# Maxima matmuls of two neighbouring heads issued together and spread by the work between them

## The chip, the cores and the metric

One Trainium2 chip. The kernel runs on 8 of its cores; cores 0 to 3 are one die, 4 to 7 the other. All cores run the same program. Cores 0 to 3 work on batch element 0, cores 4 to 7 on element 1; each computes its whole sequence through the first two layers and its own quarter of the queries in the last. The metric is the device time of the slowest core in microseconds (us).

## The reference

Four blocks one after the other on x (2 x 1024 x 288), steered by a condition vector. The first rotates x in a 64-dimensional subspace (QR and matrix exponential). The other three are transformer layers with 16 heads of 18 dimensions and a feed-forward of 1152; here they are layers 0, 1 and 2. Layer 0 has a mixture of 4 experts, layer 1 normalises queries and keys. The change is in the attention, which all three share:

```
scores = jnp.einsum('blhd,bmhd->bhlm', q * scale, k)
attn = jax.nn.softmax(scores, axis=-1)
o = jnp.einsum('bhlm,bmhd->blhd', attn, v).reshape(b, l, c)
return o @ W_proj + b_proj
```

The softmax subtracts each row's largest score. For that the kernel computes the scores twice: once with the high parts of queries and keys alone, to get the maxima, and once exactly.

## The kernel before, in words

Heads are taken four at a time (a quad, padded to 32 rows a head), so there are 4 quads. In layers 0 and 1 the 1024 queries are cut in two halves of 512, which gives 8 parts (`PARTS`); in layer 2 a core has 256 queries, which gives 4 parts. A part runs over the keys in 8 steps of 128 (`TPB`), so layers 0 and 1 have 64 steps and layer 2 has 32. In this text a step is numbered through a layer, from 0.

In step `at` TensorE issues, in three thirds: the first two heads' scores of the next step (`scores(at + 1, 0)`), the other two heads' (`scores(at + 1, 1)`), and the weighing of the values with this step's exponentials (`weigh(at)`, eight instructions for four heads). ScalarE computes the exponentials (line 899), two heads in one instruction. Scores wait for the exponentials of the step before in the same bank of `psS`; the weighing waits for the exponentials of its own step.

Between these TensorE fills in other tasks, planned in `Plan`:
- **maxima** (`max`, line 1161, in layer 2 line 1155): one matmul gives 128 tokens against 512 keys for one head. VectorE reduces it to one column (line 1034). A part of layers 0 and 1 has 32 of them, of layer 2 16. They are computed during the part before. Neighbouring ones are of heads 0, 2, 1, 3 in turn (0, 1, 2, 3 in layer 2), whose operands lie in rows 0 to 63 and 64 to 127 alternately.
- **turn** (line 1164): when a part's maxima are all reduced, VectorE combines them (line 1047), TensorE transposes them, VectorE negates them (line 1038), and SP's queue copies them as a row into the stacked queries `qr`.
- **sums** (line 1168) and **outs** (line 1086): the sums of the exponentials of a finished part, their reciprocals (VectorE, line 1040) spread over the heads, and the product (line 1043).
- **qk** and **v** (line 1092): projections of 512 tokens to queries or keys, or of 128 tokens to values, seven or eight matmuls each; ScalarE takes them out of the bank (lines 933, 942, 958, 959). **var**, **recip** and **spread** are the normalisation of queries and keys in layer 1.

Each task but recip takes the next bank of a ring: `RING = 3` banks of `psM` in the main loop (in the opening ahead of it, 4 banks of `psS` as well). `fill` first waits until the task that had this bank before has been served by VectorE or ScalarE. All engines run their instructions in order; VectorE and ScalarE serve the tasks in the order in which `Plan` lists them.

The plan before gives each maxima a step of its own choice (`shift`), at even distances over the eight steps between two turns. The other tasks stand in `beside`. A step's two lists are merged, and the merged list is cut into three equal lengths, one behind each third of the step. A step without other tasks then has one maxima behind the first scores, one behind the second, and two behind the weighing.

Of the kernel before, what the change touches and what calls it, by code (L numbers as in the profile page):

```python
# [38 lines left out]
TPB = SEQ // P  # L39
# [490 lines left out]
class Plan:  # L530
# [7 lines left out]

    def __init__(self, norm, queries):
        self.norm = norm
        self.few = queries < SEQ
        self.width = min(CH, queries)
        self.halves = queries // self.width
        self.tiles = [("q", c, self.width) for c in range(self.halves)] + [("k", c, CH) for c in range(CPB)]
        self.parts = QUADS * self.halves
        self.part_tiles = self.width // P
        self.n_max = 4 * self.part_tiles * CPB
        self.numbers, self.index, self.bank_user, self.banks = [0, 0], {}, [], []  # L550
        self.ring, self.last_in = RING + 4, {}
        p = [self.projection(n) for n in range(QUADS)]
        values = [("v", 0, t) for t in range(TPB)]
        opening = []
        for c in range(CPB):
            opening += [("xT", 0, (c, f)) for f in range(FT)] + [("xlow", 0, c)]
        cut = len(self.tiles)
        ahead = 6
        if norm:
            opening += [("bcen", 0, 0)] + p[0][:cut] + values[0:2] + p[0][cut:cut + 1] + values[2:3]  # L560
            opening += p[0][cut + 1:cut + 2] + values[3:4] + p[0][cut + 2:]
            opening += self.merge(self.maxima(0), p[1][:cut]) + values[4:ahead] + p[1][cut:cut + 2]
        elif self.few:
            ahead = TPB
            opening += p[0] + values[:4] + p[1] + values[4:] + self.merge(self.maxima(0), p[2] + p[3])
        else:
            opening += p[0] + self.merge(self.maxima(0), values[:4]) + values[4:ahead]
        lead = 5 if self.few else 3
        beside = [[] for _ in range(self.parts * TPB)]
        for t, value in enumerate(values[ahead:]):  # L570
            beside[t].append(value)
        for n in range(1, 1 if self.few else QUADS):
            start = (n - 1) * self.halves * TPB
            for i, t in enumerate(p[n]):
                if norm and n == 1:
                    if i < cut + 2:
                        continue
                    at = start + (i - cut - 2) // 2
                elif norm:
                    at = start + (i - cut - 1 if i < cut else (-1, -1, 1, 1, 2, 2)[i - cut])  # L580
                elif n == 1:
                    at = start - 1 if i < 2 else start + 2 * (i - 2)
                else:
                    at = start - 1 if i < 1 else start + (TPB - lead) * i // len(p[n])
                (beside[at] if at >= 0 else opening).append(t)
        shift = [[] for _ in range(self.parts * TPB)]
        for g in range(1, self.parts):
            seq = self.maxima(g)
            for i, t in enumerate(seq):
                ahead = lead if g > 1 else 1  # L590
                at = (g - 1) * TPB - ahead + (TPB - lead + ahead) * i // len(seq)
                (shift[at] if at >= 0 else opening).append(t)
        for g in range(self.parts):
            for kind, at in (("sums", (g + 1) * TPB + 1), ("outs", (g + 1) * TPB + 2)):
                beside += [[] for _ in range(at + 1 - len(beside))]
                beside[at].append((kind, g, 0))
        self.opening = [self.task(*t) for t in opening]
        self.ring, self.opened = RING, dict(self.last_in)
        n_steps = self.parts * TPB
        self.steps = [[self.task(*t) for t in self.merge(shift[at], beside[at])] for at in range(n_steps)]  # L600
        self.closing = [self.task(*t) for now in beside[n_steps:] for t in now]

    def projection(self, n):
# [35 lines left out]
def attention(nc, d, k, l, x, room, wqkv_in, oT, weights):  # L639
# [5 lines left out]
    plan = Plan(norm, queries)  # L645
# [11 lines left out]
    with ExitStack() as ph:  # L657
# [15 lines left out]
        v = sb("v", [P, TPB, QUADS * P])  # L673
# [24 lines left out]
        if norm:  # L698
# [5 lines left out]
            var = sb("var", [P, NT * 4 * TPC])  # L704
# [17 lines left out]
        def max_tile(e):  # L722

            pair, h = divmod(e, 4)
            return (h if few else (0, 2, 1, 3)[h]), pair // CPB, pair % CPB
# [10 lines left out]
        def bank(use):  # L736

            b = plan.banks[use][0]
            return psM[:, b, :] if b < RING else psS[:, b - RING, :]

        def after(eng, kind, n, e):

            by_act, at = plan.index[kind, n, e]
            eng.wait_ge(act_served if by_act else dve_served, at + 1)
# [335 lines left out]
        def _(pe):  # L1080
# [19 lines left out]
            def fill(task):  # L1100

                kind, n, e, at, use = task
                if use is None:
                    return
                before = plan.banks[use][1]
                if before is not None:
                    after(pe, *plan.bank_user[before])
                ps = bank(use)
                if kind == "xT":
                    c, ft = e  # L1110
# [9 lines left out]
                elif kind == "qk":  # L1120
# [4 lines left out]
                    cols, at = slice(column(n, e) * P, (column(n, e) + 1) * P), slice(c * CH, c * CH + w)  # L1125
                    terms = [(w_[:, a, cols], x_[:, a, at]) for x_, w_ in ((XH, WH), (XL, WH), (XH, WL)) for a in range(2)]
                    r = split_product(ps[:, 0:w], terms + [(W8[:, cols], X8[:, at])])
                elif kind == "v":
# [5 lines left out]
                    at, cols = slice(e * P, (e + 1) * P), slice(QK, NW)  # L1134
# [3 lines left out]
                elif kind == "var":  # L1138
                    after(pe, "qk", n, NT - 1)
                    for j in range(NT):  # L1140
                        for t in range(TPC):
                            at = 4 * (TPC * j + t)
# [4 lines left out]
                elif kind == "max":  # L1147
                    unit, half = divmod(n, HALVES)
                    h, t, c = max_tile(e)
# [41 lines left out]
            def weigh(at):  # L1191

                g, kt = divmod(at, TPB)
                if kt == 0 and g:
                    pe.wait_ge(u_ok, g)
                if g == 0:
                    after(pe, "v", 0, kt)
                pe.wait_ge(ex, 2 * at + 2)
                n = g // HALVES
                for h in range(4):  # L1200
                    r = pe.matmul(psO[HP * h:HP * (h + 1), 0:QW], v[:, kt, n * P + HP * h:n * P + HP * (h + 1)],  # L1201
                                  probs[kt % 2][:, h, :], start=(kt == 0), stop=(kt == TPB - 1))
                r.then_inc(pv, 1)
# [3 lines left out]
            for task in plan.opening:  # L1207
                fill(task)
            for pr in range(2):
                scores(0, pr)  # L1210
            for at in range(PARTS * TPB):
                step = plan.steps[at]
                cuts = [len(step) * a // 3 for a in range(4)]
                for third in range(3):
                    if third == 2:
                        weigh(at)
                    elif at + 1 < PARTS * TPB:
                        scores(at + 1, third)
                    for task in step[cuts[third]:cuts[third + 1]]:
                        fill(task)  # L1220
            for task in plan.closing:
                fill(task)
# [613 lines left out]
```

## Time and profile before

| | |
|---|---|
| median of 3 runs | 1509.64 us (1507.47 to 1533.8) |
| profiled execution | 1509.74 us |
| its span on the slowest core (core 4) | 1508.0 us |
| spans of the 8 cores | 1485.7 to 1508.0 us |
| busy on core 4: TensorE, VectorE, ScalarE, GpSimd | 1251.6, 887.3, 665.4, 272.3 us |
| attention loop with maxima, layer 0 | about 300 to 504 us of the span |
| the same, layer 1 | about 953 to 1176 us |
| the same, layer 2 | about 1402 to 1443 us |

PE is TensorE's matmuls, PEld its weight loads, DVE VectorE, ACT ScalarE, POOL GpSimd, SP the engine that issues most DMAs. L1161 is line 1161 of the kernel. PEclk is the granted TensorE clock as a share of full speed: 1.00 is 2.4 GHz, 0.50 is 1.2 GHz. A row of the timeline gives start, duration, engine, line and operation, the tiles written and read, how many like instructions in succession it stands for, and in brackets the engine's idle time before it with what ended it. A row of the list of waits gives who waited for whom, the total in us, how often, and the longest. Matmuls are pipelined: the duration of one contains the loading and draining of the array, so that two durations overlap where the starts are closer.

### The profile page before, as it was taken

The page shows a single profiled execution, that of the slowest core. Times are in us where ns is not written, and L with a number is a line of the kernel's source. Part 1 is how long each engine was busy: PE and PEld are TensorE (multiplying, and loading weights), DVE is VectorE, ACT ScalarE, POOL GpSimd, SP SyncE. Part 2 cuts the span into 40 slices and gives each one's busy share as a digit, 9 for nine tenths or more (in the row PEclk, how much of TensorE's full clock was granted, in tenths as well). Part 3 has the DMA queues.
Part 4 walks back from the last instruction along what each step waited for, and adds up shares of the span by engine and source line. Part 5 has one row for each costly group of instructions (what it writes and reads, how often), then busy time and mean ns, then how long its engine had stood idle before and what let it go on. Part 6 is the DMA issues. An engine that isn't in the chain of part 4 may idle for free. (4 is left out here: it accounts for less than half of the span.)

```text
span 1508.0 us, 20206 instructions; the slowest of 8 cores (1485.7 to 1508.0 us)
## 1 busy us (share of the span) xinstructions
PE 1251.6 (83%) x7383; PEld 793.8 (53%) x7383; DVE 887.3 (59%) x2026; ACT 665.4 (44%) x1066; POOL 272.3 (18%) x240
## 2 busy tenths in 40 slices
PE   4778877898989977889799877999999857869885
PEld 2333436544443356778689765545444346856444
DVE  4777858566768354765733556575768263462634
ACT  2333314255656723233234342566666623343463
POOL 1100105000010022560600121101010021065313
PEclk9999977799999977999899887798999978978698
DMA  7313100202202023202000002020202031002230
GB/s 201 73 37 73 37 1 8 53 16 60 50 7 53 1 103 145 83 0 83 1 0 1 1 1 56 5 53 5 52 7 51 1 110 63 1 22 48 50 109 10
DMA packets 21434, 65.26 MB, mean 43 GB/s; under 512 B 6890, under 2 KB 10946, under 8 KB 19416
## 3 DMA queue, kind: packets, MB, share of 16 engines
q1 hardware_dynamic: 19032, 60.43, 14.3%
q0 software_dynamic: 2304, 3.54, 1.0%
q8 instruction: 59, 0.97, 0.3%
q14 instruction: 39, 0.32, 0.1%
HBM read 42.54 MB, written 0.33 MB: 28 GB/s over the span
## 5 line engine op out<-in xcount | busy, mean ns | idle before, releaser
L1034 DVE TENSOR_REDUCE a_stats<-a_psM 128x1 f32<-128x512 f32 x520 | 330.6, 685 | 121.6 <-PE a_psM L1161 93.0
L899 ACT ACTIVATE a_shared<-a_psS 128x1024 f32<-128x1024 f32 (+1 forms) x320 | 285.0, 938 | 179.3 <-PE a_psS L1187 178.4
L1676 DVE TENSOR_TENSOR g_gl<-g_g,g_gh 128x512 fp32r<-128x512 f32 (+1 forms) x99 | 90.0, 913 | 181.7 <-ACT g_g L1644 181.5
L1161 PE MATMUL a_psM<-a_kh,a_qz 64*128 64x512 f32 x469 | 171.6, 491 | 15.6 <-DVE a_stats L1034 4.1
L1201 PE MATMUL a_psO<-a_shared,a_v 128*32 128x512 f32 (+1 forms) x1280 | 165.8, 592 | 0.8 <-ACT a_shared L899 0.7
L1187 PE MATMUL a_psS<-a_qr,a_kr 55*128 55x512 f32 (+1 forms) x640 | 153.3, 430 | 9.9 <-DMA a_qr<-a_mh 4.2
L1161 PEld LDWEIGHTS a_psM<-a_kh,a_qz 64*128 64x128 f32 x469 | 71.8, 196 | 152.6 <-DVE a_stats L1034 119.9
L1187 PEld LDWEIGHTS a_psS<-a_qr,a_kr 55*128 55x128 f32 x640 | 84.7, 201 | 43.0 <-ACT a_shared L899 23.9
L1643 ACT ACTIVATE g_gh<-g_psU,f_b1e 128x512 fp32r<-128x512 f32 (+1 forms) x63 | 41.5, 659 | 122.2 <-PE g_psU L1705 122.2
L1720 PE MATMUL g_psA<-f_W2H,g_gh 128*128 128x288 f32 x234 | 71.5, 306 | 16.3 <-DVE g_gl L1676 10.1
L449 PE MATMUL r_psR<-r_A,r_sel 128*128 128x288 f32 (+42 forms) x128 | 44.1, 427 | 45.5 <-DVE r_A L355 38.1
L278 ACT ACTIVATE r_scr<-r_psR 64x288 f32<-64x288 f32 (+31 forms) x64 | 24.4, 382 | 120.0 <-PE r_psR L449 120.0
L1720 PE MATMUL g_psA<-f_W2L,g_gh 128*128 128x288 f32 x234 | 70.7, 302 | 0.0
L1720 PE MATMUL g_psA<-f_W2H,g_gl 128*128 128x288 f32 x234 | 70.5, 301 | 0.0
L458 PE MATMUL r_psZ<-r_wc,r_silu 96*1 96x387 f32 x144 | 58.4, 496 | 7.5 <-DMA r_bc<-in_b_cond 7.5
L1643 ACT ACTIVATE g_gh<-g_psU,g_b1e 128x512 fp32r<-128x512 f32 x36 | 24.8, 689 | 84.4 <-PE g_psU L1705 84.4
L1034 DVE TENSOR_REDUCE a_stats<-a_psS 128x1 f32<-128x512 f32 x56 | 35.4, 682 | 40.8 <-PE a_psS L1155 33.3
L1720 PEld LDWEIGHTS g_psA<-f_W2H,g_gh 128*128 128x128 f32 x234 | 45.3, 194 | 21.0 <-DVE g_gl L1676 18.9
L1458 PE MATMUL p_ps<-early_wp,room 128*128 128x288 f32 x144 | 45.6, 483 | 12.9 <-DVE early_wp L1376 9.3
L1705 PE MATMUL g_psU<-f_XH,f_W1H 128*128 128x512 f32 (+1 forms) x126 | 41.1, 410 | 13.8 <-ACTq L1633 13.8
L1720 PE MATMUL g_psA<-g_W2H,g_gh 128*128 128x288 f32 x144 | 43.6, 303 | 10.1 <-DVE g_gl L1676 10.1
L474 PEld LDWEIGHTS r_psF<-ident 128*128 128x128 f32 x256 | 34.2, 194 | 33.0 <-issue 31.7
(322 smaller groups left out, 2490.2 us busy)
## 6 DMA issues: line engine op xcount, KB each, us to landing
r_wc<-in_w_cond SPq DMA_DIRECT2D x8, 1306.1 KB
f_raw<-in_w SPq DMA_DIRECT2D x5, 1728.0 KB, 8.0
f_raw<-in_w SPq DMA_DIRECT2D x6, 1296.0 KB, 10.4
room<-in_wqkv SPq DMA_DIRECT2D x3, 2304.0 KB, 11.0
a_qr<-a_qh SPq DMA_DIRECT2D x64, 72.0 KB
a_kr<-a_kh SPq DMA_DIRECT2D x64, 72.0 KB
a_qz<-a_qh SPq DMA_DIRECT2D x64, 36.0 KB
a_qr<-a_ql SPq DMA_DIRECT2D x32, 72.0 KB
```

The source lines that it names most:

```text
L449: pe.matmul(psR[:, s:W], sel[:, :], A[:, s:W], start=True, stop=True).then_inc(row, 1)
L458: r = pe.matmul(psZ[0:NB, (p + c) % 2, 0:CC], silu[:, f, :], wc[:, p, f, c * CC:(c + 1) * CC], start=(f == 0), stop=(f == 2))
L899: act.activation(probs[kt % 2][:, 2 * pr:2 * pr + 2, :], psS[:, 2 * pr:2 * pr + 2, 0:QW], ACT.Exp, scale=SCALE).then_inc(ex, 1)
L1034: r = dve.tensor_reduce(mx[:, h * TPW + t, c:c + 1], ps, AX, ALU.max)
L1161: r = pe.matmul(ps, qz[n % 2][rows, h % 2, t * P:(t + 1) * P], kh[unit % 2][rows, keys], start=True, stop=True)
L1187: r = pe.matmul(psS[:, h, 0:QW], kr[n % STACKS][rows, h // 2, kt * P:(kt + 1) * P], qr[n % STACKS][rows, h // 2, half * QW:(half + 1) * QW ...
L1201: r = pe.matmul(psO[HP * h:HP * (h + 1), 0:QW], v[:, kt, n * P + HP * h:n * P + HP * (h + 1)], probs[kt % 2][:, h, :], start=(kt == 0), st ...
L1458: r = pe.matmul(ps[:, n % 4, 0:C], o, wpg[:, q, :], start=(q == 0), stop=(q == QUADS - 1))
L1643: act.activation(gh[:, g % GS, :], psU[:, g % GS, 0:ch], func, bias=bias)
L1676: dve.tensor_tensor(gl[:, g % GS, :], g32[:, g % GS, :], gh[:, g % GS, :].bitcast(F32), ALU.subtract).then_inc(glow, 1)
L1705: r = pe.matmul(psU[:, g % GS, 0:ch], lhs, rhs, start=(a == 0), stop=(a == len(terms) - 1))
L1720: r = pe.matmul(psA[:, t, 0:C], lhs[:, h % GS, cols], rhs[e % 2][:, kt, :], start=(kt == 0 and a == 0), stop=(kt == KT - 1 and a == 2))
```

## The change

Three things are altered, in the planner and in TensorE's program; no instruction is added or removed, and no other engine's program changes but for the order in which it serves the tasks.

- Each step has three slots, one behind each third, and the tasks in them are fixed by the planner (`slots`). The other tasks keep their step; with fewer than three in a step they stand from the second slot on.
- Maxima go by pairs (2j, 2j + 1). Each slot has an amount of work in microseconds, `OWN_WORK` for the scores and the weighing themselves and `WORK` for other tasks. Going through the slots between two turns, the planner gives a slot as many pairs as the work passed, its own included, has passed multiples of the total over the number of pairs. In the third slot pairs stand behind the other tasks, in the first two ahead of them. The turn stands in the last slot.
- `fill` lets the first maxima of a pair wait for the bank of the second as well, if the next task is its partner. The second then finds its bank free.

Of each layer's first parts, the opening holds fewer maxima: in layers 0 and 1 two of the second part's, where there were six, in layer 2 four where there were five.

```
--- before.py
+++ after.py
+    OWN_WORK = (0.25, 0.25, 1.0)
+    WORK = dict(qk=1.7, v=2.0, var=1.5, recip=0.0, spread=1.3, sums=0.4, outs=1.3)
...
-        shift = [[] for _ in range(self.parts * TPB)]
-        for g in range(1, self.parts):
-            seq = self.maxima(g)
-            for i, t in enumerate(seq):
-                ahead = lead if g > 1 else 1
-                at = (g - 1) * TPB - ahead + (TPB - lead + ahead) * i // len(seq)
-                (shift[at] if at >= 0 else opening).append(t)
...
+        n_steps = self.parts * TPB
+        slots = [[] for _ in range(3 * n_steps)]
+        for at in range(n_steps):
+            n = len(beside[at])
+            for i, t in enumerate(beside[at]):
+                slots[3 * at + (1 + i if n < 3 else 3 * i // n)].append(t)
+        work = [self.OWN_WORK[i % 3] + sum(self.WORK[t[0]] for t in slots[i]) for i in range(3 * n_steps)]
+        pairs = [[] for _ in slots]
+        for g in range(1, self.parts):
+            seq = self.maxima(g)
+            ahead = lead if g > 1 else 1
+            first, end = 3 * ((g - 1) * TPB - ahead), 3 * (g * TPB - lead)
+            total, passed, k = sum(work[max(first, 0):end]) + sum(self.OWN_WORK) * max(-first, 0) / 3, 0.0, 0
+            for i in range(first, end):
+                passed += work[i] if i >= 0 else sum(self.OWN_WORK) / 3
+                upto = len(seq) if i == end - 1 else 2 * int(self.n_max // 2 * passed / total)
+                for t in seq[k:upto]:
+                    if i >= 0:
+                        pairs[i].append(t)
+                    else:
+                        opening.append(t)
+                k = max(k, upto)
         self.opening = [self.task(*t) for t in opening]
         self.ring, self.opened = RING, dict(self.last_in)
-        n_steps = self.parts * TPB
-        self.steps = [[self.task(*t) for t in self.merge(shift[at], beside[at])] for at in range(n_steps)]
+        both = [b + p if i % 3 == 2 else p + b for i, (b, p) in enumerate(zip(slots, pairs))]
+        self.slots = [[self.task(*t) for t in now] for now in both]
+        self.steps = [sum(self.slots[3 * at:3 * at + 3], []) for at in range(n_steps)]
...
-                before = plan.banks[use][1]
-                if before is not None:
-                    after(pe, *plan.bank_user[before])
+                both = kind == "max" and e % 2 == 0 and plan.bank_user[use + 1] == ("max", n, e + 1)
+                for before in (plan.banks[use][1], plan.banks[use + 1][1] if both else None):
+                    if before is not None:
+                        after(pe, *plan.bank_user[before])
...
-                step = plan.steps[at]
-                cuts = [len(step) * a // 3 for a in range(4)]
...
-                    for task in step[cuts[third]:cuts[third + 1]]:
+                    for task in plan.slots[3 * at + third]:
                         fill(task)
```

## Rows read from the trace of the kernel before

**Rows 1.** The head of the page.
```profile
span 1508.0 us, 20206 instructions; the slowest of 8 cores (1485.7 to 1508.0 us)
```

**Rows 2.** Stretches: length; busy PE, PEld, DVE, ACT, POOL (instructions); PEclk, DMA.
```profile
300.00:504.00 204.00, 186.49 (x1188) 83.65 (x1187) 146.17 (x244) 122.24 (x136) 15.42 (x11) 0.95 0.15 35
...
953.00:1176.00 223.00, 207.65 (x1623) 101.71 (x1622) 157.40 (x262) 141.10 (x162) 15.20 (x12) 0.94 0.13 29
...
1402.00:1443.00 41.00, 38.95 (x311) 19.53 (x308) 29.24 (x50) 22.66 (x42) 8.56 (x13) 0.75 0.31 94
```

**Rows 3.** The list of waits, layer 0, 329 to 504 us.
```profile
PEld a_psM L1161 <- DVE a_stats L1034: 51.5, 70, 1.7
DVE a_stats L1034 <- PE a_psM L1161: 42.6, 64, 1.8
...
PEld a_psM L1161 <- ACT a_t L959: 7.6, 6, 1.8
```

**Rows 4.** The timeline of the weight loads in one ordinary step.
```profile
397.73 0.19 PEld L1161 LDWEIGHTS a_psM<-a_kh,a_qz 64*128 64x128 f32 x2 [0.84 <-DVE a_stats L1034]
397.84 0.19 PEld L1187 LDWEIGHTS a_psS<-a_qr,a_kr 55*128 55x128 f32 x2
...
399.01 0.18 PEld L1161 LDWEIGHTS a_psM<-a_kh,a_qz 64*128 64x128 f32 x1 [0.51 <-DVE a_stats L1034]
399.44 0.16 PEld L1201 LDWEIGHTS a_psO<-a_shared,a_v 128*32 128x32 f32 x8 [0.24 <-issue]
400.43 0.19 PEld L1161 LDWEIGHTS a_psM<-a_kh,a_qz 64*128 64x128 f32 x2 [0.84 <-DVE a_stats L1034]
```

**Rows 5.** The timeline of the matmuls in the same step.
```profile
397.74 0.50 PE L1161 MATMUL a_psM<-a_kh,a_qz 64*128 64x512 f32 x2
398.07 0.62 PE L1187 MATMUL a_psS<-a_qr,a_kr 55*128 55x512 f32 x3
```

**Rows 6.** VectorE's timeline: the step's first reduction; four in a later step.
```profile
398.27 0.69 DVE L1034 TENSOR_REDUCE a_stats<-a_psM 128x1 f32<-128x512 f32 x1 [0.22 <-PE a_psM L1161]
...
411.06 2.49 DVE L1034 TENSOR_REDUCE a_stats<-a_psM 128x1 f32<-128x512 f32 x4 [0.53 <-PE a_psM L1161]
```

**Rows 7.** The timeline of the matmuls around sums and outs.
```profile
404.40 1.05 PE L1168 MATMUL a_psM<-sumrow,a_u 128*128 128x4 f32 x8
405.39 0.50 PE L1161 MATMUL a_psM<-a_kh,a_qz 64*128 64x512 f32 x1
...
408.09 1.08 PE L1086 MATMUL a_psM<-ident,a_inv 128*32 128x128 f32 x32
409.10 0.50 PE L1161 MATMUL a_psM<-a_kh,a_qz 64*128 64x512 f32 x1
```

**Rows 8.** The timeline of a projection: its first matmul, and what follows it.
```profile
383.63 0.74 PE L1092 MATMUL a_psM<-a_XH,a_WH 128*128 128x512 f32 x2
...
385.47 0.49 PE L1161 MATMUL a_psM<-a_kh,a_qz 64*128 64x512 f32 x1
```

**Rows 9.** The timeline of the weight loads in a step with a turn.
```profile
414.92 0.16 PEld L1201 LDWEIGHTS a_psO<-a_shared,a_v 128*32 128x32 f32 x8 [0.25 <-issue]
415.92 0.18 PEld L1161 LDWEIGHTS a_psM<-a_kh,a_qz 64*128 64x128 f32 x1 [0.84 <-DVE a_stats L1034]
417.46 0.09 PEld L1164 LDWEIGHTS a_psM<-ident,a_top 128*16 128x16 f32 x1 [1.36 <-DVE a_stats L1034]
417.69 0.18 PEld L1187 LDWEIGHTS a_psS<-a_qr,a_kr 55*128 55x128 f32 x2
...
418.81 0.16 PEld L1201 LDWEIGHTS a_psO<-a_shared,a_v 128*32 128x32 f32 x8 [0.36 <-issue]
```

**Rows 10.** Two stretches around another turn, at 391.1 us; columns as in rows 2.
```profile
389.60:391.10 1.50, 0.48 (x5) 0.17 (x1) 1.18 (x3) 0.01 (x1) 0.00 (x0) 1.00 0.00 0
391.40:393.40 2.00, 2.00 (x12) 1.16 (x12) 1.05 (x3) 1.20 (x2) 0.00 (x0) 0.50 0.00 1
```

## The prediction

> **What bounds the kernel now.** I read the page's head first: the span of the slowest core is 1508.0 us [rows 1], and the profiled execution took 1509.74 us, 0.1 us from the median of the three runs (1509.64), so a sum made against this execution holds for the median. Then the table of busy time by stretch [rows 2]: the change acts only while maxima are computed, in 204 us of layer 0, 223 us of layer 1 and 41 us of layer 2. TensorE is busy 91% to 95% of these, VectorE about 71%. Everything else of the 1508 us is untouched; a change of 2% (30 us, about what a measurement of this kernel can tell from no change) needs 6.5% of these 468 us.
>
> The list of waits says who holds whom there [rows 3]: TensorE's weight loads for maxima wait 51.5 us for VectorE's reductions, VectorE waits 42.6 us for the maxima. Each waits for the other, so the order decides. The timeline of one ordinary step (two score pairs, one weighing, four maxima) shows how [rows 4 to 6]. The step runs from one pair of maxima to the next, 397.73 to 400.43: 2.70 us. After the weighing two maxima start together, heads in opposite halves of the array, 0.50 us for both: maxima already run side by side. The third runs between the scores. The fourth, at 399.01, waits: its bank is the one of the first, whose reduction begins at 398.27 and takes 0.69. So from the first maxima of a pair to the next matmul in its bank pass 399.01 - 397.73 = 1.28 us. The weighing takes 0.99 (399.44 to 400.43). VectorE needs 2.49 for four reductions, 0.62 each [rows 6], and idles the other 0.21. At 2.70 a step, TensorE stalls about 0.25 and VectorE 0.21.
>
> **Part 1, the wait.** The first of a pair now waits for two banks of the ring of three, its own and its neighbour's. For neighbouring pairs the neighbour's bank is that of the first maxima of the pair before. So no pair can start less than 1.28 us after the last one: I call this the floor. It is no dearer for VectorE (two reductions take 1.24), but TensorE runs in order: behind the waiting pair stand scores, weighing and projections, and behind these ScalarE's exponentials. Before, a lone matmul could use the third bank while two reductions ran; now that bank waits for its partner.
>
> **Part 2, the places.** There are three slots in a step, and a pair is given to a slot when the estimated work passes a multiple of the distance. The weighing alone counts 1.0 of a step's 1.5; a part of eight steps counts 12.0 plus 1.7 for sums and outs, so the distance is 13.7/16 = 0.86, less than one weighing. Pairs therefore come in bunches. The formula worked for steps 37 to 44 of layer 0 (S a pair of scores, W the weighing, P a pair of maxima) gives: W P | S P S W P | S S P W P | S S W P P | S S P sums W P | S S P P outs W P | S S P W P | S S W P P turn.
>
> From pair to pair this costs, with the pieces of [rows 4, 5, 7]:
> - nothing, S or S S between (PP, PSP, PSSP): TensorE needs 0.4 to 0.9, so the floor rules: 8 gaps of 1.28 = 10.24.
> - W: a pair without a follower holds TensorE 0.43 (399.01 to 399.44), plus 0.99: 2 gaps of 1.42 = 2.84.
> - S W: the scores begin 0.34 after the pair (397.73 to 398.07) and end 0.33 later for the follower: 0.67 + 0.99 = 1.66.
> - S S W: another score pair 0.22: 0.89 + 0.99 = 1.88; 2 gaps, 3.76.
> - sums W and outs W: their bank waits for the pair's predecessor's second reduction, 0.62 behind: about 0.65, then 0.99 or 1.01 (404.40 to 405.39, 408.09 to 409.10), then 0.99: 2.63 + 2.65 = 5.28.
> - turn S S W: the turn stands 1.54 behind a lone last maxima (415.92 to 417.46) [rows 9]; of a pair the second reduction ends 0.62 later, so 2.16; 0.23 to the scores (417.46 to 417.69), 0.78 for them, 0.99: 4.16.
>
> Sum 27.9. Before, the same eight steps take 6 x 2.70 + 1.0 + 1.0 for sums and outs + a step with the turn of 3.89 (414.92 to 418.81) less one of the six, that is 5 x 2.70 + 3.69 + 3.71 + 3.89 = 24.8 at full clock. **Loss 3.1 us in a part**, because only a step of the form S S P W P stays at 2.70 (1.28 + 1.42), and none gets below on average. There are six such parts: 18.6.
>
> **Part 3, parts with projections.** A projection takes 1.84 (383.63 to 385.47) [rows 8]. Layer 0's two such parts, by the same walk: 1.88 + 8 x 1.28 + 2 x 3.7 (projection, W, S) + 2 x 1.6 + 2 x 4.5 (projection, W, sums or outs) + 4.16, about 35.8. Before: 8 x 2.70 + 4 x 1.84 + 2.0 + 1.2 = 32.2, plus the waits for a bank that ScalarE empties late, 7.6 us over two parts [rows 3], 36.0; with a pair ahead of it that bank is asked for later, so this wait goes. Equal; I take +1 each for stalls that the walk misses: 2. Layer 1's two parts with three projections: 8 x 1.28 + 2 x 1.88 + 1.66 + 2.63 + 2.65, twice 3.48 for a projection and W behind a pair (0.65 + 1.84 + 0.99), 3.0 from the turn to the next pair, and 0.43 + 1.84 + 0.99 for the third projection, together 34.2, against 8 x 2.70 + 2.0 + 1.2 + 3 x 1.84 = 30.3: 7.8 for both. Its two parts with variances and spreads keep their tasks in the same order around the same waits: 0, with 4 us to either side. The first four steps of layers 0 and 1 get four maxima from the opening (2.5 us of VectorE, by which the opening gets shorter); about 1 of stalls each: 2. Layer 2, with half the maxima a step: 1. **Sum 31 us.** All queues but TensorE's keep their order of kinds; VectorE and ScalarE follow the new order, and SP's transfers of the maxima start behind the turn as before, with a slower TensorE ahead of them, so nothing new waits there.
>
> **Part 4, the clock.** At a turn TensorE is busy 0.48 of 1.50 us, and just behind it the granted clock is 0.50, the 1.2 GHz level: scores then take twice as long [rows 10]. Over layer 0's stretch the mean grant of 0.95 means 20 us at the low level, in layer 1's 0.94 some 27 us [rows 2]. The new stalls (0.86 in each PP, 0.4 in each PSSP, some 1.7 at the turn) add to 6 to 7 us in a part of 28, where TensorE stalls some 3 of 25 now. The old rows don't show where between these the clock falls, so I bound it: from no more low stretches than now (0) to twice as many (47 us more at half speed, half of it lost: 23 us); a gain I exclude, since TensorE idles longer than before at every turn. Since part of a low stretch falls into stalls that exist anyway, I take 7, nearer to the low end. Forecast 1509.7 + 31 + 7 = 1548.
>
> One page speaks of this. The Trainium skill, page TensorE: Matmul & The Clock Gate, section A second HAM failure mode: psum-queue depth-cycling, says that where matmul groups cycle through PSUM banks, short idle times between the groups can make the clock swing between its levels. That is the upper bound, 1509.7 + 31 + 23 = 1564; the row at the turn agrees that a short stall can lower the clock, and no row shows it for shorter ones.
>
> **Rivals.**
> (a) Pairs pay: the forecast falls if pairs come to banks already free. Then a step has no lone maxima ahead of the weighing and TensorE needs 1.42 + 0.89 = 2.31, less than VectorE's 2.49, so VectorE sets the step: 2.70 - 2.49 = 0.21, in some 104 steps with maxima 22 us, and a low stretch or two saved: 1485. It decides where pairs are at least 1.28 apart without a stall. For: TensorE is 91% busy, and sums, outs and projections give distance. Against: two maxima share the array already [rows 5], and ring and slots force the bunches. Not slower, 0.06, and over 2% faster only with the clock's help.
> The Trainium skill, page TensorEngine Tiling (Array Packing), has both sides: Theoretical Speedup gives up to 2x for 64-row operands, PSUM Bottleneck says that packing speeds up TensorE and not the emptying of PSUM. The rows side with the second: 0.50 for two maxima, 1.24 for their reductions; by the first the time would be (a).
> (b) About as now, within 2%: the stalls fall where TensorE already waited, at the turn and behind ScalarE's late banks, and the parts with projections gain what the others lose: from 0 to +29, centre 1526. For: the parts of layer 0 with projections come out equal. Against: an ordinary step's stall is only 0.25. 0.28.
> (c) The forecast, 1540 to 1564: 0.55.
> (d) The clock is low in most of the stretch: over 1565, some 1578. 0.11.
> That the change doesn't do what it says (no equal distances in time) is part of (b) to (d).
>
> **How the numbers follow.** Slower by over 2% is (c) and (d), 0.66; within 2% (b) and most of (a), 0.31; faster 0.03. For 8 in 10 the range leaves out (a), and the far tail of (d), and takes in (b) from 1514 on, where the losing parts cancel: 1514 to 1582.
>
> **What would show it.** In an ordinary part of the changed kernel: two pairs of maxima without work between them 1.28 apart; eight steps in 27 to 29 us; steps S S W at 1.9 and steps with three pairs above 5. In the list of waits, the wait of maxima for reductions grows from 51.5 us to over 90 in the same part of layer 0; mean granted clock 0.95 or below. I am wrong if pairs start less than 1.2 apart, if ordinary steps run at 2.5 or less, or if the clock stays near 1.0 in spite of the stalls.

## The result, and the profile after

The changed kernel takes 1595.34 us (median of four runs, 1586.87 to 1604.52), the kernel before 1509.60 beside it: **1.0558 times as long, 95% interval 1.0451 to 1.0664**, some 84 us. The direction was forecast, the size was not: 1548 us was named, and 1595 lies above the range. The profiled execution took 1604.52 us and is the slowest of the four. In some executions the cores of one die run at a lower granted clock and take some per cent longer; the ratios, and the two times each given for e3 and e5, leave these out, the other medians don't.

The head of the page and the same three stretches as before, on the slowest core; columns as in [rows 2], the last but two is the granted clock.

```profile
span 1602.8 us, 20488 instructions; the slowest of 8 cores (1565.9 to 1602.8 us)
```

```profile
300.00:543.00 243.00, 195.39 (x1193) 82.43 (x1197) 151.17 (x248) 119.73 (x134) 15.32 (x11) 0.87 0.12 29
1003.00:1249.00 246.00, 203.56 (x1583) 95.59 (x1579) 156.62 (x258) 137.68 (x158) 15.26 (x12) 0.89 0.12 26
1475.00:1532.00 57.00, 48.21 (x319) 22.64 (x323) 30.68 (x54) 21.58 (x41) 6.80 (x10) 0.53 0.22 66
```

Against [rows 1, 2]: the span grew by 95 us on this slowest core, and the three stretches from 204, 223 and 41 us to 243, 246 and 57. They hold nearly the same number of instructions; the 282 more in the head are semaphore instructions of TensorE's weight loads, that is the added waits, so that no work was added. TensorE was busy 91% to 95% of them and is now busy 80% to 85%, and of this busy time more is at half speed: the clock fell from 0.95, 0.94 and 0.75 to 0.87, 0.89 and 0.53.

The list of waits of layer 0, from the same first step (329 us) to the end of the stretch: us in total, times, longest.

```profile
PEld a_psM L1181 <- DVE a_stats L1053: 71.4, 74, 1.7
DVE a_stats L1053 <- PE a_psM L1181: 57.1, 56, 4.4
PE a_psM L1181 <- DVE a_stats L1053: 28.1, 46, 1.1
```

The weight loads of the maxima wait 71.4 us for reductions, where [rows 3] had 51.5. The 28.1 us of the third row are nearly the same stretches of time, seen at the matmul: counted once, the two rows make 73 us. A load can wait while a matmul still runs, so what TensorE lost is better read from the time without any matmul. In layer 0's stretch that was 204 - 186.49 = 17.5 us before and is 243 - 195.39 = 47.6 now. VectorE waits longer too, 57.1 against 42.6: neither engine gained.

The weight loads of an ordinary part of layer 0 (start, duration, engine, line, operation, count; in brackets the idle time before and who ended it). Maxima are line 1181, scores 1207, weighing 1221, sums 1188, outs 1105, the turn 1184.

```profile
490.45 0.18 PEld L1181 LDWEIGHTS a_psM<-a_kh,a_qz 64*128 64x128 f32 x2 [0.84 <-DVE a_stats L1053]
...
492.35 0.19 PEld L1181 LDWEIGHTS a_psM<-a_kh,a_qz 64*128 64x128 f32 x2 [0.84 <-DVE a_stats L1053]
493.69 0.22 PEld L1181 LDWEIGHTS a_psM<-a_kh,a_qz 64*128 64x128 f32 x2 [1.16 <-DVE a_stats L1053]
493.80 0.45 PEld L1207 LDWEIGHTS a_psS<-a_qr,a_kr 55*128 55x128 f32 x4
495.04 0.22 PEld L1181 LDWEIGHTS a_psM<-a_kh,a_qz 64*128 64x128 f32 x2 [0.79 <-DVE a_stats L1053]
495.57 0.97 PEld L1188 LDWEIGHTS a_psM<-sumrow,a_u 128*128 128x128 f32 x8 [0.32 <-DVE a_stats L1053]
...
508.69 0.22 PEld L1181 LDWEIGHTS a_psM<-a_kh,a_qz 64*128 64x128 f32 x2 [1.16 <-DVE a_stats L1053]
510.83 0.09 PEld L1184 LDWEIGHTS a_psM<-ident,a_top 128*16 128x16 f32 x1 [1.93 <-DVE a_stats L1053]
```

Where [rows 4] had lone maxima between other work, all maxima now come as x2. Two pairs without work between them are 493.69 - 492.35 = 1.34 us apart, and two with both scores between them 495.04 - 493.69 = 1.35: the floor, here 1.28 on paper. The gap with S S W is 492.35 - 490.45 = 1.90 (1.88 on paper), and the turn starts 510.83 - 508.69 = 2.14 behind the last pair (2.16 on paper). The matmuls of the same stretch show that TensorE stands still in these gaps:

```profile
493.73 0.50 PE L1181 MATMUL a_psM<-a_kh,a_qz 64*128 64x512 f32 x2 [0.87 <-DVE a_stats L1053]
...
495.07 0.50 PE L1181 MATMUL a_psM<-a_kh,a_qz 64*128 64x512 f32 x2 [0.38 <-DVE a_stats L1053]
...
510.87 0.27 PE L1184 MATMUL a_psM<-ident,a_top 128*16 128x128 f32 x1 [1.64 <-DVE a_top L1066]
```

Two stretches around the turn at 480.07, and one in layer 2; columns as in [rows 2].

```profile
477.60:480.00 2.40, 0.41 (x2) 0.09 (x2) 1.95 (x4) 0.48 (x1) 2.32 (x1) 1.00 0.00 0
481.10:487.80 6.70, 6.25 (x26) 1.59 (x23) 2.58 (x4) 3.73 (x4) 0.00 (x0) 0.50 0.23 53
1475.00:1486.00 11.00, 8.38 (x44) 3.46 (x44) 6.45 (x10) 2.77 (x6) 4.16 (x9) 0.50 0.39 90
```

TensorE is busy 0.41 of 2.40 us, and behind that the granted clock is 0.50, the 1.2 GHz level, for all of 6.7 us: the picture of [rows 10], with a longer hole. In layer 2 the clock is at that level for whole steps on end.

**Where the 84 us lie.** Means over all eight cores, of each kernel's profiled execution; in brackets the time at the low level, from the granted clock of each core. A stage runs from the layer's first weighing to the last step that has maxima. "Behind" are the 12 steps of layer 2 that follow.

| kernel | span | layer 0 | layer 1 | layer 2 | behind |
|---|---|---|---|---|---|
| before | 1497.9 | 198.7 (14.5) | 217.5 (26.4) | 41.1 (19.7) | 15.2 (0) |
| after | 1582.3 | 235.4 (56.5) | 243.7 (50.4) | 52.5 (39.4) | 20.6 (16.9) |
| e1, stalls filled | 1525.2 | 215.4 (8.8) | 230.2 (18.8) | 44.6 (13.7) | 15.2 (0) |
| e2, places alone | 1560.2 | 222.6 (36.1) | 242.8 (60.2) | 47.6 (27.6) | 20.3 (15.6) |
| e3, wait alone | 1561.3 | 232.2 (41.6) | 249.2 (58.0) | 43.1 (22.4) | 15.3 (0) |
| e4, two pairs a step | 1515.8 | 202.2 (15.9) | 224.8 (33.3) | 45.4 (27.4) | 18.3 (9.3) |
| e5, turn filled | 1546.6 | 227.1 (32.4) | 236.2 (32.4) | 46.8 (19.1) | 15.2 (0) |
| e6, pairs filled | 1552.0 | 221.9 (27.4) | 232.0 (23.1) | 50.5 (33.0) | 20.4 (16.1) |
| e7, before + turn filled | 1489.7 | 196.3 (4.0) | 216.3 (20.5) | 40.5 (12.2) | 15.2 (0) |
| e8, two pairs + filled | 1489.0 | 195.7 (4.6) | 216.9 (19.4) | 40.4 (11.9) | 15.2 (0) |

The mean span grew by 84.4, of which 36.7 + 26.2 + 11.4 + 5.4 = 79.7 lie in these four columns. The low time in them grew from 60.6 to 163.2 us. What the table can't say is cause and effect: a stall makes a step longer by itself, and it lowers the clock. The experiments part the two.

### The profile page after: what moved, and what is told of

Read it like the earlier page. It is cut to its first block and busy times, and to the rows that moved or that the text cites. A ratio compares the mean times of both kernels' runs of the same rounds, so it can differ in the third digit from the quotient of the medians.

```text
span 1602.8 us, 20488 instructions; the slowest of 8 cores (1565.9 to 1602.8 us)
## 1 busy us (share of the span) xinstructions
PE 1277.0 (80%) x7383; PEld 796.7 (50%) x7383; DVE 888.2 (55%) x2026; ACT 665.4 (42%) x1066; POOL 271.9 (17%) x240
## 5 line engine op out<-in xcount | busy, mean ns | idle before, releaser
L1053 DVE TENSOR_REDUCE a_stats<-a_psM 128x1 f32<-128x512 f32 x525 | 338.0, 686 | 188.9 <-PE a_psM L1181 140.9
L1221 PE MATMUL a_psO<-a_shared,a_v 128*32 128x512 f32 (+1 forms) x1280 | 192.6, 682 | 0.7 <-ACT a_shared L918 0.7
L1181 PE MATMUL a_psM<-a_kh,a_qz 64*128 64x512 f32 x473 | 126.6, 517 | 65.7 <-DVE a_stats L1053 63.4
L1181 PEld LDWEIGHTS a_psM<-a_kh,a_qz 64*128 64x128 f32 x473 | 51.9, 198 | 202.2 <-DVE a_stats L1053 145.3
L1207 PE MATMUL a_psS<-a_qr,a_kr 55*128 55x512 f32 (+1 forms) x640 | 129.6, 457 | 13.8 <-ACT a_shared L918 6.5
L1207 PEld LDWEIGHTS a_psS<-a_qr,a_kr 55*128 55x128 f32 x640 | 71.0, 226 | 69.1 <-ACT a_shared L918 44.8
L1661 ACT ACTIVATE g_gh<-g_psU,g_b1e 128x512 fp32r<-128x512 f32 x36 | 24.8, 689 | 89.2 <-PE g_psU L1723 89.2
L1738 PEld LDWEIGHTS g_psA<-f_W2H,g_gh 128*128 128x128 f32 x234 | 47.9, 205 | 18.8 <-DVE g_gl L1694 16.6
L1221 PEld LDWEIGHTS a_psO<-a_shared,a_v 128*32 128x32 f32 x1280 | 29.7, 120 | 48.7 <-issue 34.6
L1401 POOL TENSOR_TENSOR f_W1L<-f_raw,f_W1H 128x2304 fp32r<-128x2304 f32 x3 | 15.8, 5253 | 218.8 <-ACT f_W L1500 218.8
L1723 PE MATMUL g_psU<-f_XH,f_W1H 128*128 128x512 f32 (+1 forms) x126 | 41.6, 415 | 13.8 <-ACTq L1651 13.8
L1053 DVE TENSOR_REDUCE a_stats<-a_psS 128x1 f32<-128x512 f32 x51 | 32.4, 682 | 36.1 <-PE a_psS L1175 31.6
```

The lines of the kernel that those rows point to most:

```text
L1053: r = dve.tensor_reduce(mx[:, h * TPW + t, c:c + 1], ps, AX, ALU.max)
L1181: r = pe.matmul(ps, qz[n % 2][rows, h % 2, t * P:(t + 1) * P], kh[unit % 2][rows, keys], start=True, stop=True)
L1207: r = pe.matmul(psS[:, h, 0:QW], kr[n % STACKS][rows, h // 2, kt * P:(kt + 1) * P], qr[n % STACKS][rows, h // 2, half * QW:(half + 1) * QW ...
L1661: act.activation(gh[:, g % GS, :], psU[:, g % GS, 0:ch], func, bias=bias)
L1723: r = pe.matmul(psU[:, g % GS, 0:ch], lhs, rhs, start=(a == 0), stop=(a == len(terms) - 1))
L1738: r = pe.matmul(psA[:, t, 0:C], lhs[:, h % GS, cols], rhs[e % 2][:, kt, :], start=(kt == 0 and a == 0), stop=(kt == KT - 1 and a == 2))
```

## The experiments

The theories, named A, W and P with their rivals in the expectations, answer two questions. Is the part of the loss that the summed stalls don't explain a loss of clock (A), or are the new order's stalls themselves dearer than summed? And does the loss come from the wait for two banks (W) or from the places (P)?

**e1: the stalls filled with throw-away matmuls.** Order and waits stay. In each pair that follows closely behind another, up to two matmuls are put ahead of the wait for the partner's bank and write the pair's own free bank; seven small ones go ahead of the turn's wait. All of these results are overwritten.

```diff
+                        for _ in range(spare):     # 0, 1 or 2
+                            pe.matmul(ps, qz[...], kh[...], start=True, stop=True)
+                        if partner is not None:
+                            after(pe, *plan.bank_user[partner])
                         r = pe.matmul(ps, qz[...], kh[...], start=True, stop=True)
                 elif kind == "turn":
+                    for _ in range(7):
+                        pe.matmul(ps[:, 0:P], k["ident"][:, :], k["ident"][:, :], start=True, stop=True)
                     pe.wait_ge(comb, n + 1)
```

> The changed kernel with idle time of TensorE filled: a maxima matmul is repeated once or twice into its own, already free bank ahead of the wait for the partner's bank (only where nothing but scores stands since the last pair), and seven small matmuls stand ahead of each turn's wait; all are overwritten. No wait and no place is altered. Theory A (the clock: the new stalls lower TensorE's clock, and that is over a third of the loss): the time at the low clock level in the maxima stretches of layers 0 and 1 falls from some 100 us to below 40 and the time to 1535 to 1560 us. Theory B (the waits and the bunches are the whole loss, the low clock only fills time in which TensorE waits anyway): 1580 to 1605 us, whatever the clock does.

Measured: 1538.03 us, 1.0175 times before (1.0088 to 1.0262). More matmuls, and 57 us less than the changed kernel. The same stretches, on its slowest core:

```profile
300.76:518.91 218.15, 206.07 (x1363) 99.01 (x1362) 148.38 (x244) 118.23 (x133) 15.36 (x11) 0.96 0.13 32
971.91:1203.49 231.58, 220.64 (x1760) 113.04 (x1751) 156.00 (x258) 137.28 (x158) 15.32 (x12) 0.95 0.12 28
1429.76:1474.22 44.46, 43.05 (x367) 24.59 (x365) 30.55 (x54) 20.80 (x41) 7.16 (x11) 0.85 0.30 85
```

The clock is back at 0.96 and 0.95, and in layer 2 at 0.85. Two pairs without work between them, and the first and the last weighing of the eight steps that the prediction walked through (fillers are line 1188, maxima 1191, weighing 1233):

```profile
463.46 0.16 PEld L1233 LDWEIGHTS a_psO<-a_shared,a_v 128*32 128x32 f32 x8 [0.37 <-issue]
...
472.00 0.19 PEld L1191 LDWEIGHTS a_psM<-a_kh,a_qz 64*128 64x128 f32 x2 [0.84 <-DVE a_stats L1053]
472.10 0.42 PEld L1188 LDWEIGHTS a_psM<-a_kh,a_qz 64*128 64x128 f32 x2
473.28 0.19 PEld L1191 LDWEIGHTS a_psM<-a_kh,a_qz 64*128 64x128 f32 x2 [0.75 <-DVE a_stats L1053]
...
491.18 0.16 PEld L1233 LDWEIGHTS a_psO<-a_shared,a_v 128*32 128x32 f32 x8 [0.37 <-issue]
```

The pairs are 473.28 - 472.00 = 1.28 apart, so the fillers lie in time that was idle anyway. The eight steps take 491.18 - 463.46 = 27.7 us; on paper they took 27.9. In the changed kernel the same eight steps, 480.96 to 511.73, take 30.8, and the two just behind the turn, where the clock is low, 4.65 and 3.85 of them, against 2.94 and 2.70 here. So A: in such a part order and waits cost what was summed, and nearly all of the rest is clock. A small piece is not: a pair that follows a closely standing one starts 1.28 us behind it in e1 and 1.34 where TensorE stands idle, about half a microsecond for the eight such gaps of a part.

**e2: the places alone.** The new places, with each maxima matmul waiting for its own bank only.

```diff
-                for before in (plan.banks[use][1], plan.banks[use + 1][1] if both else None):
+                before = plan.banks[use][1]
```

> The changed places, but each maxima matmul waits for its own bank alone, as before the change. Theory P (the places cost it: four maxima in a bunch are paced by the reductions, 0.62 us each, with one wait or with two): 1570 to 1600 us. Theory W (the wait for two banks costs it): the first of a pair starts some 0.6 us sooner behind another pair, and the time comes back to 1510 to 1540 us.

Measured: 1567.69 us, 1.0375 (1.0305 to 1.0445). Between the theories, slightly under what P asks: the places alone make some two thirds of the loss, and on these places the wait adds 28 us.

**e3: the wait alone.** The places of before, where the first of two neighbours waits for both banks even if its partner stands in the next slot.

```diff
-                before = plan.banks[use][1]
+                for before in (plan.banks[use][1], plan.banks[use + 1][1] if both else None):
```

> The places of before, with the wait for the partner's bank added. Theory W (the wait costs, because the third bank is left empty until its partner is free): in an ordinary step the lone maxima matmul ahead of the weighing waits for the reduction of the step's second instead of its first, 0.62 us later, so that the step takes 3.3 us in place of 2.70; over some 100 steps 1545 to 1570 us. Theory P (only the places cost): 1505 to 1525 us.

Measured: 1567.7 and 1572.6 us, 1.0406 (1.0316 to 1.0496), at the upper end of what W names. An ordinary step, from one weighing (line 1202) to the next; the row between them is the fourth maxima matmul of the step (line 1162):

```profile
483.24 0.16 PEld L1202 LDWEIGHTS a_psO<-a_shared,a_v 128*32 128x32 f32 x8 [0.24 <-issue]
...
486.17 0.18 PEld L1162 LDWEIGHTS a_psM<-a_kh,a_qz 64*128 64x128 f32 x1 [1.17 <-DVE a_stats L1034]
486.60 0.16 PEld L1202 LDWEIGHTS a_psO<-a_shared,a_v 128*32 128x32 f32 x8 [0.24 <-issue]
```

The step takes 3.36 us instead of 2.70, and the load ahead of the weighing had 1.17 us of idle time in front of it where [rows 4] has 0.51. So W holds too: each half of the change alone costs about 4%. They are not a sum (3.75% and 4.06% against 5.58%). That they overlap because both make TensorE wait for a bank at the same places is likely, and not shown.

**e4: two pairs in every step.** The wait stays. The places by time are replaced by two pairs at fixed slots, S S P W P.

```diff
+            takes = [i for i in range(first, end) if i % 3]
...
-                upto = len(seq) if i == end - 1 else 2 * int(self.n_max // 2 * passed / total)
+                upto = len(seq) if i == end - 1 else k + 2 * (i in takes)
```

> The changed kernel with the wait for two banks, but exactly two pairs in each step: one behind the second scores, one behind the weighing (one a step in layer 2, three in the first steps of layers 0 and 1). Theory P (bunches cost, the pair's wait is free where a pair always has scores or the weighing on both sides): each ordinary step is 1.28 + 1.42 = 2.70 us as before, 1500 to 1525 us. Theory W (the wait costs wherever pairs stand): 1540 us or more.

Measured: 1525.48 us, 1.0103 (1.0035 to 1.0171). An ordinary step (weighing is line 1225):

```profile
458.04 0.16 PEld L1225 LDWEIGHTS a_psO<-a_shared,a_v 128*32 128x32 f32 x8 [0.25 <-ACT a_shared L922]
...
460.84 0.16 PEld L1225 LDWEIGHTS a_psO<-a_shared,a_v 128*32 128x32 f32 x8 [0.24 <-issue]
```

2.80 us, near the 2.70 of before. With pairs spread evenly over the steps, the wait for two banks costs little; what the change lost, it lost by bunches *and* the wait. Mostly P. The 1% that is left, some 15 us, could be the longer turn (a step with a turn takes 4.28 here, 3.89 before), the 0.10 us in each ordinary step, of which layers 0 and 1 have 50, or the clock. e8 fills the idle time to see.

**e5 and e6: which stalls lower the clock.** The changed kernel with only the turn filled, and with only the pairs filled; the edits are the two halves of e1's.

> The changed kernel with the seven small matmuls ahead of each turn's wait alone; the stalls between pairs stay empty. Theory A1 (the long stall at the turn lowers the clock, shorter ones don't): low clock and time as in the run with all stalls filled, 1530 to 1550 us. Theory A2 (the stalls of 0.4 to 0.9 us between pairs lower it too): about half of the low time stays, some 50 us in layers 0 and 1 together, and the time is 1555 to 1580 us.

> The changed kernel with the repeated maxima in the stalls between pairs alone; the turn's stall stays empty. Theory A1: little is won, 1575 to 1600 us. Theory A2: the low time that doesn't begin at a turn goes, some 50 us stay, and the time is 1550 to 1580 us.

Measured: e5 1555.1 and 1557.3 us; e6 1562.75, 1.0355 (1.0321 to 1.0390). By mean span the turn alone gives back 35.7 us and the pairs alone 30.3, both together 57.1: each kind of stall lowers the clock (A2). With the turns filled, about half of the low time stays (83.9 of 163.2 us in the table). One such low stretch in e5, first the matmuls, then two stretches in the columns of [rows 2]; line 1191 is maxima, 1111 the projection, 1219 scores, 1233 weighing:

```profile
453.11 0.73 PE L1111 MATMUL a_psM<-a_XH,a_WH 128*128 128x512 f32 x2
...
454.91 1.06 PE L1233 MATMUL a_psO<-a_shared,a_v 128*32 128x512 f32 x8
...
458.36 0.50 PE L1191 MATMUL a_psM<-a_kh,a_qz 64*128 64x512 f32 x2 [1.07 <-DVE a_stats L1053]
458.66 0.67 PE L1219 MATMUL a_psS<-a_qr,a_kr 55*128 55x512 f32 x4
459.69 0.50 PE L1191 MATMUL a_psM<-a_kh,a_qz 64*128 64x512 f32 x2 [0.36 <-DVE a_stats L1053]
461.04 0.67 PE L1191 MATMUL a_psM<-a_kh,a_qz 64*128 64x512 f32 x2 [0.84 <-DVE a_stats L1053]
461.64 1.22 PE L1111 MATMUL a_psM<-a_XH,a_WH 128*128 128x512 f32 x2
...
464.81 1.06 PE L1233 MATMUL a_psO<-a_shared,a_v 128*32 128x512 f32 x8
```

```profile
457.50:460.90 3.40, 1.48 (x8) 0.77 (x8) 3.30 (x7) 1.77 (x2) 0.14 (x1) 1.00 0.01 2
461.20:464.60 3.40, 3.40 (x9) 2.17 (x8) 1.58 (x3) 0.00 (x0) 0.00 (x0) 0.50 0.02 5
```

Three idle times of 1.07, 0.36 and 0.84 us between pairs of maxima, no turn among them; then the clock is at 0.50, and the projection that follows takes 464.81 - 461.64 = 3.17 us where the one before took 454.91 - 453.11 = 1.80. This is the wait's second price: it is paid by work behind the stall.

**e7: the kernel before, its turns filled.** Five small matmuls ahead of each turn's wait, overwritten by the turn.

```diff
                 elif kind == "turn":
+                    for _ in range(5):
+                        pe.matmul(ps[:, 0:P], k["ident"][:, :], k["ident"][:, :], start=True, stop=True)
```

> The kernel before with five small matmuls ahead of each turn's wait, nothing else. If the turn's stall lowers the clock there too and the low time costs half of itself: the 17 us of low time at turns in layers 0 and 1 go, 5 to 10 us are won, 1499 to 1505 us. If the low time lies in stalls anyway: 1508 to 1512 us.

Measured: 1497.76 us, **0.9925 (0.9897 to 0.9952)**, 11 us faster than before and a little more than expected.

```profile
296.42:492.68 196.26, 185.06 (x1248) 86.52 (x1247) 145.53 (x243) 119.39 (x134) 15.40 (x11) 0.99 0.14 36
950.61:1168.22 217.61, 209.03 (x1649) 104.69 (x1648) 154.07 (x257) 136.56 (x158) 15.22 (x12) 0.95 0.12 30
1394.51:1434.32 39.81, 39.81 (x343) 21.74 (x343) 29.92 (x53) 21.18 (x40) 7.39 (x11) 0.87 0.34 96
```

Of layer 0's 14.5 us at the low level 4.0 are left, and the clock reads 0.99. The turn's stall cost the kernel before some time too, with nothing of the change in it. By mean span the gain is 8.2 us, and only 4.2 of it lie in the columns of the table. The rest lies outside them, where turns are filled too and the low time is 22 us smaller; what it comes from was not parted further.

**e8: two pairs a step, stalls filled.** The edits of e4 and e1 together.

> Two pairs in each step, with the wait for two banks, and the idle time filled as in the first experiment (one repeated matmul where two score pairs stand between, seven small ones at the turn). If what two pairs a step lost against the kernel before is the clock: 1495 to 1512 us. If it is the longer turn of a pair (its second reduction ends 0.62 us later, 14 turns, some 9 us): 1512 to 1525 us.

Measured: 1496.26 us, **0.9914 (0.9880 to 0.9948)**: faster than both kernels; against before by less than 2%, but with an interval below 1. Weighings (line 1237) in layer 0, the second pair of rows around a turn:

```profile
451.62 0.16 PEld L1237 LDWEIGHTS a_psO<-a_shared,a_v 128*32 128x32 f32 x8 [0.25 <-issue]
454.33 0.16 PEld L1237 LDWEIGHTS a_psO<-a_shared,a_v 128*32 128x32 f32 x8 [0.25 <-issue]
...
467.36 0.16 PEld L1237 LDWEIGHTS a_psO<-a_shared,a_v 128*32 128x32 f32 x8 [0.25 <-issue]
471.65 0.16 PEld L1237 LDWEIGHTS a_psO<-a_shared,a_v 128*32 128x32 f32 x8 [0.24 <-issue]
```

The step with the turn still takes 4.29: the longer turn is there and the 1% of e4 is gone, so most of it wasn't that. Two things were won by the filling. An ordinary step takes 2.71 where e4's took 2.80, both at a granted clock of 1.00; and the low time in the table falls from 85.9 to 35.9 us. From e4 to e8 every stage falls, 5.0 us in layer 2 and 3.1 behind it among them, and behind it no low time is left. How the 1% divides between the two was not measured. e8 and e7 are not told apart (their intervals overlap): pairs with two in every step are no better than the old order with its turns filled, and no worse.

## Why the prediction was right in sign and wrong in size

**Part 1, the wait: right.** The floor was 1.28; it is 1.28 where the stall is filled (e1) and 1.34 to 1.35 where TensorE stands idle. That the pair's wait alone costs time, e3 shows.

**Part 2, the places: right, to 0.2 us.** The order of the eight steps is the one walked through: durations in the changed kernel are 1.90 for S S W, and 5.20, 5.12 and 5.38 for the steps with three pairs. Eight steps at full clock take 27.7 (e1), 27.9 on paper. An execution has 48 light parts (those without projections and variances), six on each of eight cores. Those without any low time take 24.9 us before (22 of the 48, 24.8 on paper), 27.7 in e1 (42) and 28.1 in the changed kernel (5). So the order costs 3.2 us in a part, and 3.1 was summed. With low time included, the six light parts take 167.1 us in e1 and 152.4 before, by means over the cores: 14.7 more, where 18.6 was summed, mostly because before has more low time in them than e1 (7.0 against 2.6 us).

**Part 3, the rest: too small.** By the same means, e1 against before: layer 0's two parts with projections +3.7 (2 summed), layer 1's two with three projections +5.5 (7.8), its two with variances -0.6 (0), the first steps +6.3 (2), layer 2 +3.5 (1). With the light parts that makes 33, against a sum of 31. That they are so close is luck, as e1 has 19 us less low time in the stages than before. At the price of the next paragraph this hides some 7 us, so the order by itself costs about 40 in the stages, 9 more than summed. The terms that were too small are layer 0's projections (parts without low time take 34.2 before and 37.1 in e1, +3 each where 1 stood), the first steps, and layer 2. Outside the stages e1 is 5.6 us shorter than before, partly ahead of the first step, where fewer maxima stand in the opening; its low time is smaller there too.

**Part 4, the clock: this is the step that failed.** I took 7 us, from a bound of 0 to 23. Measured, it is some 40. In the stages of the table the low time grew by 102.6 us, from 60.6 to 163.2. Its price can be read in two ways. Against e1, the same order with its idle time filled, the changed kernel has 121.9 us more low time there and is 46.8 us longer, 0.38 us for each, or 0.33 without the half microsecond a part that e1 showed not to be clock. And two cores of one execution of e6 with 8.1 and 41.0 us of low time in layer 0 need 215.3 and 226.6 there, 0.34 us for each; in e2, layer 1, cores with 47.8 (the mean of three) and 85.3 us need 238.3 and 251.9, 0.36. A line through all eight cores of the changed kernel has a slope of 0.42 in layer 0 and 0.48 in layer 1; in the other kernels it is 0.3 to 0.5, and once 0.21. At 0.33 to 0.42 the 102.6 us cost 34 to 43. With about 40 for the order this meets the 79.7 of the table.

What in the step was off is thus the amount of low time, not the price of a low microsecond: half of it was assumed lost, slightly more than measured. The amount was bound by "twice as many low stretches", 47 us more. In layers 0 and 1 alone it grew by 66.0 us. And layer 2 was left out of the step altogether: its stage and the steps behind it have 36.6 us more at the low level, and 16.8 us of the loss, of which the order explains 3.5 by e1 as it stands, and some 6 if e1's smaller low time is added back.

Two reasons behind the number fell. "Part of a low stretch falls into stalls that exist anyway" speaks for a low price, not for few low stretches. And the bound took the present low stretches once to twice, though [rows 10] showed that the clock fell behind about one microsecond of idle time, and the change makes several idle times near that size: in the eight steps above 0.87, 0.84 and 0.87 us behind PP, besides 1.64 at the turn. Counting by what a low stretch begins with (means of the cores, layers 0 and 1; what begins within 4 us behind a turn is the turn's): behind a turn 15 us before and 49 after; elsewhere 26 before and 58 after. The new stalls away from the turns weigh as much as the turns.

That the clock falls away from turns too stood in the trace of before, outside the rows that the prediction read. At 428.98 us a maxima matmul has waited for a bank that ScalarE emptied late, and no turn is near (columns of the two stretches as in [rows 2]):

```profile
428.98 0.79 PE L1161 MATMUL a_psM<-a_kh,a_qz 64*128 64x512 f32 x1 [1.45 <-ACT a_t L959]
```

```profile
427.50:428.90 1.40, 0.04 (x1) 0.00 (x0) 0.69 (x1) 1.40 (x3) 0.00 (x0) 1.00 0.00 0
428.90:432.30 3.40, 3.32 (x15) 1.36 (x15) 1.97 (x3) 1.97 (x3) 1.27 (x1) 0.50 0.14 33
```

The Trainium skill, page TensorE: Matmul & The Clock Gate, section A second HAM failure mode: psum-queue depth-cycling, says that short idle times between groups that cycle through PSUM banks can make the clock swing. The trace agrees: in e5 the clock fell behind idle times of at most 1.07 us, and filling those alone (e6) took the ratio from 1.0558 to 1.0355. I quoted this rule and took a value near the other end, because none of the rows I had read showed a fall away from a turn.

**The rivals.** (d), the clock low in most of the stretch, named some 1578 and is the nearest; it had 0.11. Its condition doesn't hold in layers 0 and 1 as such (56.5 of 235 us low), but does in layer 2 (39.4 of 52.5). (a) fails where it said it would be decided: pairs don't come to free banks, they stand idle in front of them. (b), centred on 1526 and reaching to 1539, is about where e1 ends (1538): the change without its loss of clock.

**What would show it.** Pairs 1.28 apart (1.34), steps of 1.9 and above 5, and a clock of 0.95 or below (0.87) came. Eight steps in 27 to 29 us came only where the clock holds. The wait over 90 us did not come: its row grew from 51.5 to 71.4.

Not settled: why the clock is so low between layers 0 and 1 on the two slowest cores of the changed kernel, where no maxima of a later part are computed (154 us low on both, 106 to 130 on the others; some 10 us of the mean loss against e1 lie outside the stages), and how e5's and e6's gains share the time that both give.

## What to carry to other kernels

A stall of TensorE has two prices: its own length, and the clock of the work behind it. When a change adds short stalls, take from the profile where the granted clock already falls, count every new stall of that size, in every stage that has them, and charge 0.35 to 0.4 us, as measured here, for each microsecond that then runs at the low level. Where idle time can't be avoided, a few throw-away matmuls into a bank that the next matmul overwrites, ahead of the wait, kept the clock up and cost less than they gave: a light part without low time takes 25.2 us in e7 and 24.9 before, and the kernel is 0.75% faster. And pairs that go through a ring of three banks lost 1% when spread evenly (e4) and 5.6% in bunches: space them evenly first.

## What was not expected of the hardware

**A busy TensorE stayed at the low level.** Behind layer 2's maxima (rows of the changed kernel, then of e1, columns as in [rows 2]):

```profile
1533.00:1553.00 20.00, 20.00 (x152) 9.05 (x150) 0.63 (x2) 11.83 (x23) 0.00 (x0) 0.50 0.01 2
```

```profile
1474.30:1489.50 15.20, 14.56 (x164) 6.77 (x165) 0.63 (x2) 13.09 (x25) 0.00 (x0) 1.00 0.01 2
```

In the changed kernel TensorE is recorded as busy without a gap for 20 us at 1.2 GHz, having come there at the low level from the stalls in front; in e1 the same kind of work runs at 2.4 GHz and is 96% busy. There are no maxima and no changed waits in these steps, yet they cost 5.4 us more (20.6 against 15.2). So a low level can outlive the stall that caused it, which also makes layer 2's loss larger than its stalls.

**Extra work made the kernel faster.** e7 adds matmuls to the kernel before and takes 0.75% off it; e1 adds them to the changed kernel and takes 3.6% off (1538.03 against 1595.34).
